# Rows of 264 columns in place of 258 for the split blocks of two graph layers

## The chip, the cores and the metric

The kernel runs on one core of one Trainium2 chip. The metric is the device time of one execution in microseconds (us). Before the change it is 1027.18 us, the median of three runs (1027.15 to 1027.28).

The core's engines work side by side and wait for one another by semaphores: PE (TensorE) multiplies matrices and writes into PSUM, DVE (VectorE) and ACT (ScalarE) work on vectors, POOL (GpSimd) and SP (SyncE) issue transfers here. PEld is PE's own loading of weights, which overlaps its matmuls.

## The reference, cut to what matters

`x` is 8192 x 128 in fp32, `adj` is 8192 x 8192 in int32 (0 or 1, symmetric, ones on the diagonal, about 1 in 256 set). Two layers follow one another, and both contract the whole adjacency matrix with a narrow matrix:

```python
def layer0(x, adj, weight, bias):
    a = adj.astype(x.dtype)
    x1 = a @ x / jnp.sum(a, axis=1, keepdims=True)
    return jnp.concatenate([x1, x], axis=1) @ weight + bias

def layer1(x, adj, W, a):
    h = jnp.einsum('ni,oi->no', x, W)
    e = (h @ a[:128])[:, None] + (h @ a[128:])[None, :]
    e = jnp.where(adj == 0, -jnp.inf, e)
    return jax.nn.softmax(e, axis=1) @ h

x = layernorm(x + layer0(x, adj, w0, b0))
x = layernorm(x + layer1(x, adj, W1, a1))
```

In the softmax the term of the row cancels, so layer 1 is a sum over the neighbours of `exp(e_j) * h_j`, divided by the sum of `exp(e_j)`: again adj times a matrix of 129 columns.

## The kernel before, in words

**Tiles and blocks.** The 8192 rows of adj are handled in 64 tiles of 128 rows, in 16 groups of four. A tile's 128 x 8192 entries come as four chunks of 1 MB (an indirect DMA of POOL, L1379, into the six slots of `adj_in`). ACT turns each chunk from int32 into one fp8 byte an entry (`edges`, L581), DVE transposes it in 32-bit words (`edgesT`, L943), and the result is the stationary operand of 64 matmuls, one for each block of 128 neighbours. Block n takes its weights from byte n modulo 4 of the words n // 4.

**The split blocks.** The moving operand is a narrow matrix in two halves of fp16: a high part of 129 columns (128 features and a count or weight) and a low part of what the high part lost. `parts0` holds it for layer 0 (high 0 to 127, the count column 128, low from column `LO` = 129 on), `parts1` for layer 1 (129 columns of each). Both are SBUF tensors of [128 partitions, 64 blocks, `XCOLS`], with `XCOLS` = 2 x 128 + 2 = 258, so blocks lie 516 bytes apart. In layer 0 a matmul streams columns 0 to 256 of a block (257 columns), in layer 1 all 258.

**The contraction.** `contract` (L387 to L392; the matmul is recorded as L391) walks over the blocks of a list and accumulates them in one PSUM bank:

```python
            rows = words.bitcast(fp8).rearrange("p (b i c) -> p b c i", i=P, c=BYTES)
            cols = moving.shape[2]
            for n in blocks:
                done = eng.matmul(bank[:, 0:cols], rows[:, n // BYTES, n % BYTES, :], moving[:, n, :],
                                  start=(n == first), stop=(n == last))
```

All its lists begin at a multiple of four and have a multiple of four blocks.

**What runs when.** In the first part PE does for each tile t the 64 matmuls of `first_layer(t)` into `ps_agg`, then `hidden` (layer 1's features of tile t - 3, through DVE's norm, a transpose L760 and a small product L767), and from tile 12 on `second_layer_inline`: layer 1's sum over those blocks that are already made, 4 x (g - 1) blocks in group g, into `ps_part`. The tiles 12 to 23 also catch up for the groups 0 to 2 (`caught`, 8 or 12 blocks, `ps_small`). DVE packs the bits of two groups of tiles into one set of words (L958), which SP stores to DRAM with the inline sums. In the second part the words come back, DVE unpacks them (L1125), and `second_layer` does the blocks that were missing, for the 64 tiles in a folded order and in four banks in turn; DVE adds the stored sums, divides, adds x1, normalizes (L1182 to L1216), and SP stores the rows. A tile's matmuls of the first part wait for all four of its transposes (`s_tr`); the transposes of tile t wait until the matmuls of tile t - 2 have left `edgesT`; the conversion of a chunk waits for its DMA and for the transpose of four chunks ago; a load waits for the slot.

**Others that use the blocks.** ACT and DVE write `parts0` (L573, L917) before the first tile. Once for each group ACT writes the high part of `parts1` (L611) and DVE the low one (L1040). L1060 reduces `parts0` four times. While blocks of `parts1` aren't needed yet, its room serves as storage for packed words and caught sums (`late_blocks`, `c_words`, `c_part`, `c_lo`). A general path with fp32 matmuls (`g_mat` in the room of `parts1`, `agg`) is there for inputs outside the ranges that the fast path takes; a flag chooses it at run time, and with these inputs it isn't taken.

Of the kernel before, what the change touches and what calls it, by code (L numbers as in the profile page):

```python
# [8 lines left out]
def bass_two_graph_layers(  # L9
# [13 lines left out]
    fp32, fp16, fp8 = mybir.dt.float32, mybir.dt.float16, mybir.dt.float8e4  # L23
# [3 lines left out]
    N, F = x.shape  # L27
    P = 128
# [5 lines left out]
    NBLK = NB * BYTES  # L34
    TILES = N // P
    GROUP = 4
# [4 lines left out]
    QUARTERS = 4  # L41
    QBLK = NBLK // QUARTERS
    HCOLS = F + 1
    XCOLS = 2 * F + 2
    LO = F + 1
    COUNT = F
    FIRST_INLINE = 3
# [8 lines left out]
    def bands_of(g):  # L56

        return g - 1 if g >= FIRST_INLINE else 0

    def done_of(g):  # L60

        return bands_of(g) if g >= FIRST_INLINE else CAUGHT[g]
# [73 lines left out]
    with ctx:  # L136
        def sb(name, shape, dt):
            return ctx.enter_context(nc.sbuf_tensor(name, shape, dt))

        def ps(name):  # L140
            return ctx.enter_context(nc.psum_tensor(name, [P, 512], fp32))

        def sem(name):
            return ctx.enter_context(nc.semaphore(name))
# [3 lines left out]
        edgesT = sb("edgesT", [P, 2, TW], u32)  # L148
        packed = sb("packed", [P, 2, TW], u32)
        parts0 = sb("parts0", [P, NBLK, XCOLS], fp16)  # L150
        parts1 = sb("parts1", [P, NBLK, XCOLS], fp16)
        x_all = sb("x_all", [P, NBLK, F], fp32)
# [1 line left out]
        h_row = sb("h_row", [P, 2, GROUP, HCOLS], fp32)  # L154
        stray = sb("stray", [P, TW // CHECKS], u32)
        agg_lo = sb("agg_lo", [P, HCOLS], fp32)
        agg = sb("agg", [P, F], fp32)
        part_lo = sb("part_lo", [P, HCOLS], fp32)
        zsum = part_lo
        z = sb("z", [P, 2, F], fp32)  # L160
        xT_late = sb("xT_late", [P, GROUP, P], fp32)
        catT = xT_late[:, 0:2, :].rearrange("p c i -> p (c i)")
        x1T = sb("x1T", [P, P], fp32)
# [27 lines left out]
        part_in = adj_flat[:, 4 * TW:4 * TW + 5 * GROUP * HCOLS].bitcast(fp32).rearrange("p (s n) -> p s n", s=5)  # L191
        y_out = edges[:, :, :, :].rearrange("p h r j -> p (h r j)").bitcast(fp32)\
            .rearrange("p (s c f) -> p s c f", s=4, c=GROUP)
        words_of_turn = [edgesT[:, 0, :], edgesT[:, 1, :], packed[:, 1, :], packed[:, 0, :]]


# [8 lines left out]
        c_words = late[:, 0:ends[0]].rearrange("p (k w) -> p k w", k=2)  # L205
# [2 lines left out]

        g_adj = adj_flat[:, 0:N]
        g_rows = x_all[:, :, :].rearrange("p n f -> p (n f)")  # L210
        g_mat = parts1[:, :, :].rearrange("p n f -> p (n f)").bitcast(fp32).rearrange("p (n f) -> p n f", f=HCOLS)
        g_e = parts0[:, :, :].rearrange("p n f -> p (n f)").bitcast(fp32)[:, 0:N]
        g_blockT = edgesT[:, 0, 0:8 * P].bitcast(fp32).rearrange("p (s i) -> p s i", s=2)
        g_x = xT_late[:, 2, :]
# [5 lines left out]
        ps_part = ps("ps_part")  # L220
# [5 lines left out]
        sums = [ps_agg[0], ps_agg[1], ps_part, ps_y]  # L226
        ps_caught = ps_small
# [82 lines left out]
        s_csum = sem("caught_summed")  # L310
# [48 lines left out]
        def wait(eng, semaphore, count):  # L359
            if not isinstance(count, int) or count > 0:  # L360
                eng.wait_ge(semaphore, count)
# [25 lines left out]
        def contract(eng, bank, words, moving, blocks, first, last):  # L387
# [5 lines that stand above are left out]
            return done  # L393
# [293 lines left out]
        def _(pe):  # L687
# [81 lines left out]
            def second_layer_inline(t):  # L769
                bands = bands_of(t // GROUP)  # L770
                pe.wait_ge(s_lo1, bands)
                wait(pe, s_partk, t - EARLY)
                contract(pe, ps_part, edgesT[:, t % 2, :], parts1, range(0, bands * GROUP), 0, bands * GROUP - 1)\
                    .then_inc(s_part, 1)

            def caught(i):
                blocks = GROUP * CAUGHT[i // GROUP]
                if i == 0:
                    pe.wait_ge(s_shift, 1)
                pe.wait_ge(s_cunp, i + 1)  # L780
                wait(pe, s_ckept, i)
                contract(pe, ps_caught, c_words[:, i % 2, :], parts1, range(blocks), 0, blocks - 1).then_inc(s_csum, 1)

            def second_layer(u, blocks):
                first = GROUP * done_of(turns[u] // GROUP)
                last = contract(pe, sums[u % 4], words_of_turn[u % 4], parts1, blocks, first, NBLK - 1)
                if blocks[-1] == NBLK - 1:
                    last.then_inc(s_sum1, 1)

            for t in range(TILES):  # L790
                if on(t, 3):
                    transpose_x1(t - 3)
                if late_group(t) is not None:
                    late_transpose_x(late_group(t))
                first_layer(t)
                if on(t, 3):
                    hidden(t - 3)
                if late_group(t) is not None:
                    late_dense_self(late_group(t))
                if inline(t):  # L800
                    second_layer_inline(t)
                if catching(t):
                    caught(t - CATCH)
                if t == 7:
                    pe.wait_ge(s_max0, 1)
                    pe.transpose(ps_small[0:1, 0:P], gate[:, 7:8], ident[:, :]).then_inc(s_max0T, 1)
                if t == 8:
                    pe.wait_ge(s_neg, 1)
                    pe.matmul(ps_small[:, 0:1], ones[0:1, :], verdict[0:1, 2:3], start=True, stop=True)\
                        .then_inc(s_bc, 1)  # L810
# [5 lines left out]
            pe.wait_ge(s_z, TILES - 1)  # L816
            transpose_x1(TILES - 3)
            second_layer(0, range(FIRST, FIRST + 8))
            hidden(TILES - 3)
            transpose_x1(TILES - 2)  # L820
            second_layer(0, range(FIRST + 8, FIRST + 16))
            hidden(TILES - 2)
            transpose_x1(TILES - 1)
            second_layer(0, range(FIRST + 16, FIRST + 24))
            hidden(TILES - 1)
            second_layer(0, range(FIRST + 24, READY))
# [13 lines left out]
            for u in range(3, TILES):  # L840
# [3 lines left out]
                if u == VERDICT:  # L844
                    pe.wait_ge(s_gate, 1)
                    for c in range(3):
                        last = pe.transpose(ps_small[0:1, c * P:(c + 1) * P], gate[:, c:c + 1], ident[:, :])
# [582 lines left out]
```

## Time and profile before

| | before |
|---|---|
| median of three runs | 1027.18 us |
| the profiled execution's own time | 1027.01 us |
| its span, first to last instruction | 1025.1 us |
| PE busy | 995.8 us (97%), 8783 matmuls |
| of these L391 | 8192 |
| PEld busy | 871.9 us (85%) |
| DVE busy | 696.8 us (68%) |
| ACT busy | 606.9 us (59%) |
| POOL busy | 282.2 us (28%) |
| moved by DMA | 301.84 MB, mean 294 GB/s |
| mean granted TensorE clock | 0.991 of full speed |

Busy time is a union: two overlapping matmuls of one engine count once, so the busy time of PE says that something was in it, not how fast it went. [...] The share of the DMA engines is the time of the packets against 16 engines' span; at about 1 they are full. "Idle before" with a name behind it is the wait of the engine just ahead of an instruction and who ended it.

### The profile page before, as it was taken

The page shows a single profiled execution, that of the slowest core. Times are in us where ns is not written, and L with a number is a line of the kernel's source. Part 1 is how long each engine was busy: PE and PEld are TensorE (multiplying, and loading weights), DVE is VectorE, ACT ScalarE, POOL GpSimd, SP SyncE. Part 2 cuts the span into 40 slices and gives each one's busy share as a digit, 9 for nine tenths or more (in the row PEclk, how much of TensorE's full clock was granted, in tenths as well). Part 3 has the DMA queues.
Part 4 walks back from the last instruction along what each step waited for, and adds up shares of the span by engine and source line. Part 5 has one row for each costly group of instructions (what it writes and reads, how often), then busy time and mean ns, then how long its engine had stood idle before and what let it go on. Part 6 is the DMA issues. An engine that isn't in the chain of part 4 may idle for free.

```text
span 1025.1 us, 22096 instructions
## 1 busy us (share of the span) xinstructions
PE 995.8 (97%) x8783; PEld 871.9 (85%) x8783; DVE 696.8 (68%) x1654; ACT 606.9 (59%) x618; POOL 282.2 (28%) x275
## 2 busy tenths in 40 slices
PE   7899999999989999999999999999999999999996
PEld 6788778888878887888888888888888888888885
DVE  2688878988777776876767665655555765665564
ACT  3988899978879788887868676756430000000000
POOL 4345444343434443443323332322000000000000
PEclk8999999999999999999999999999999999999999
DMA  9999999999999999999999999999240111222101
GB/s 274 413 420 420 421 420 420 420 420 421 420 422 416 420 419 419 417 420 421 387 369 354 406 332 344 344 323 316 87 145 14 58 65 56 88 89 89 37 19 34
DMA packets 51130, 301.84 MB, mean 294 GB/s; under 512 B 6608, under 2 KB 7888, under 8 KB 18000
## 3 DMA queue, kind: packets, MB, share of 16 engines
q0 software_dynamic: 37344, 270.03, 66.1%
q1 hardware_dynamic: 12848, 29.60, 8.5%
q8 instruction: 72, 1.18, 0.5%
q10 hardware_dynamic: 832, 0.75, 0.3%
q14 instruction: 34, 0.28, 0.1%
HBM read 286.56 MB, written 13.80 MB: 293 GB/s over the span
## 4 chain that ended last, share of the span: by engine, by line
PE 61%; DMA 28%; ACT 6%; issue 3%; POOL 1%; DVE 1%; ACTq 0%; DVEq 0%; POOLq 0%
PE ps_agg L391 33%; DMA adj_in<-in_adj_dram,chunk 28%; PE ps_part L391 22%; ACT edges L581 5%; PE ps_y L391 4%; PE ps_h L767 1%; POOL adj_in L1379 0%; POOL x_all L425 0%; ACT parts L573 0%; PE ps_x1T L760 0%; DVE packed L958 0%; ACT L597 0%; DVE edgesT L943 0%; ACT partial L568 0%; ACT x1T L587 0%
## 5 line engine op out<-in xcount | busy, mean ns | idle before, releaser
L391 PE MATMUL ps_agg<-parts,edgesT 128*128 128x257 f16 (+1 forms) x5248 | 604.5, 274 | 11.2 <-DVE edgesT L943 9.9
L391 PEld LDWEIGHTS ps_agg<-parts,edgesT 128*128 128x128 fp8e4 x5248 | 513.3, 98 | 88.7 <-DVE edgesT L943 12.0
L581 ACT ACTIVATE edges<-adj_in 128x2048 fp8e4<-128x2048 int32 x256 | 480.5, 1904 | 54.2 <-DMA adj_in<-in_adj_dram,chunk 52.0
L1379 POOL DMA_INDIRECT adj_in<-in_adj_dram,chunk x256 | 277.1, 1083 | 431.1 <-ACT edges L581 420.2
L943 DVE STREAM_TRANSPOSE edgesT<-edges 128x512 uint32<-128x512 uint32 x256 | 167.3, 690 | 60.8 <-ACT edges L581 60.1
L391 PE MATMUL ps_part<-parts,edgesT 128*128 128x258 f16 x1664 | 194.6, 273 | 0.0
L391 PEld LDWEIGHTS ps_part<-parts,edgesT 128*128 128x128 fp8e4 x1664 | 162.7, 98 | 22.7
L650 ACT ACTIVATE std<-mean_var,eps 128x1 f32<-128x1 f32 x64 | 18.9, 295 | 234.1 <-DVE mean_var L1203 234.1
L958 DVE SCALAR_TENSOR_TENSOR packed<-edgesT,packed 128x2048 uint32<-128x2048 uint32 x48 | 109.9, 2290 | 0.7
L391 PE MATMUL ps_part<-parts,packed 128*128 128x258 f16 x780 | 90.2, 273 | 0.0
L391 PEld LDWEIGHTS ps_part<-parts,packed 128*128 128x128 fp8e4 x780 | 76.2, 98 | 11.0
L1015 DVE TENSOR_SCALAR part_lo<-ps_part 128x129 f32<-128x129 f32 x52 | 15.1, 290 | 86.4 <-PE ps_part L391 86.4
L592 ACT ACTIVATE h_row<-ps_h 128x129 f32<-128x129 f32 x64 | 17.2, 269 | 64.5 <-PE ps_h L767 58.9
L391 PE MATMUL ps_y<-parts,packed 128*128 128x258 f16 x372 | 44.2, 273 | 0.0
L1182 DVE TENSOR_TENSOR part_lo<-ps_agg,adj_in 128x129 f32<-128x129 f32 x32 | 9.3, 291 | 50.4 <-PE ps_agg L391 50.4
L587 ACT ACTIVATE x1T<-ps_x1T 128x128 f32<-128x128 f32 x64 | 17.2, 268 | 40.1 <-PE ps_x1T L760 40.1
L391 PEld LDWEIGHTS ps_y<-parts,packed 128*128 128x128 fp8e4 x372 | 36.4, 98 | 5.2
L965 DVE SCALAR_TENSOR_TENSOR stray<-packed,stray 128x1024 uint32<-128x1024 uint32 x32 | 39.1, 1222 | 0.2
L1182 DVE TENSOR_TENSOR part_lo<-ps_part,adj_in 128x129 f32<-128x129 f32 x16 | 4.7, 293 | 32.6 <-PE ps_part L391 32.6
L767 PE MATMUL ps_h<-w1T,x1T 128*128 128x129 f32 x128 | 24.7, 275 | 0.7 <-ACT x1T L587 0.7
L979 DVE RECIPROCAL rcount<-ps_agg 128x1 f32<-128x1 f32 x64 | 9.2, 144 | 23.5 <-PE ps_agg L391 22.1
L985 DVE SCALAR_TENSOR_TENSOR agg_lo<-ps_agg,rcount,x_all 128x128 f32<-128x128 f32 x64 | 22.5, 351 | 2.3
(120 smaller groups left out, 670.8 us busy)
## 6 DMA issues: line engine op xcount, KB each, us to landing
adj_in<-partial_sums SPq DMA_DIRECT2D x16, 258.0 KB, 5.8
adj_in<-in_adj_dram,chunk POOLq DMA_INDIRECT x256
out_dram<-edges SPq DMA_DIRECT2D x60, 64.0 KB, 3.2
partial_sums<-partial SPq DMA_DIRECT2D x13, 258.0 KB
adj_in<-packed_adj SPq DMA_DIRECT2D x3, 832.0 KB, 5.5
packed_adj<-parts SPq DMA_DIRECT2D x2, 1024.0 KB
x_all<-in_x_dram POOLq DMA_DIRECT2D x6, 256.0 KB
x_all<-in_x_dram SPq DMA_DIRECT2D x6, 256.0 KB
```

The costliest lines, as they stand in the source:

```text
L391: done = eng.matmul(bank[:, 0:cols], rows[:, n // BYTES, n % BYTES, :], moving[:, n, :], start=(n == first), stop=(n == last))
L581: act.activation(edges[:, r // 2, r % 2, :], adj_in[:, m % SLOTS, :], ACT.Copy, scale=EDGE[t % GROUP], saturate=False).then_inc(s_conv, 1)
L587: act.activation(x1T[:, :], ps_x1T[:, 0:P], ACT.Copy).then_inc(s_x1Tc, 1)
L592: act.activation(h_row[:, t // GROUP % 2, t % GROUP, :], ps_h[:, 0:HCOLS], ACT.Copy).then_inc(s_hc, 1)
L650: act.activation(std[:, u % 2:u % 2 + 1], mean_var[:, u % 2, 1:2], ACT.Sqrt, bias=eps[:, :])\
L767: pe.matmul(ps_h[:, 0:HCOLS], x1T[:, :], w1T[:, 0:HCOLS], start=True, stop=True).then_inc(s_h, 1)
L943: dve.transpose(dst[:, r], src).then_inc(s_tr, 1)
L958: dve.scalar_tensor_tensor(word, bits, every_byte(KEPT[c] | FOREIGN), word, ALU.bitwise_and, ALU.bitwise_or).then_inc(s_pack, 1)
L965: dve.scalar_tensor_tensor(stray[:, :], packed[:, g % 2, part * width:(part + 1) * width], every_byte(FOREIGN), stray[:, :], ALU.bitwise_a ...
L985: dve.scalar_tensor_tensor(agg_lo[:, 0:F], ps_agg[t % 2][:, LO:LO + F], rcount[:, :], x_all[:, t, :], ALU.mult, ALU.add).then_inc(s_aglo, 1)
L1015: dve.tensor_scalar(part_lo[:, :], ps_part[:, LO:LO + HCOLS], BIT_SCALE[c], None, ALU.mult)\
L1379: pool.indirect_dma_start(adj_in[:, m % SLOTS, :], None, adj_chunks, bass.IndirectOffsetOnAxis(chunk[:, 0:1], 0), element_offset=first_row ...
```

## The change

Each block takes 264 columns of fp16 in SBUF, 528 bytes, in place of 258, 516 bytes. The columns that are written and read are the same: layer 0 already sliced 257 of them, layer 1 gets the view `weighted_rows` of the first 258. Both arrays grow by 64 x 6 x 2 = 768 bytes a partition. To make room the tile `agg`, used by the general path alone, becomes a view of `z`; the general path's `g_mat` cuts its view of `parts1` to the length it needs.

```diff
-    XCOLS = 2 * F + 2
+    XCOLS = 2 * F + 8
@@
-        agg = sb("agg", [P, F], fp32)
         part_lo = sb("part_lo", [P, HCOLS], fp32)
         zsum = part_lo
         z = sb("z", [P, 2, F], fp32)
+        agg = z[:, 1, :]
@@
+        weighted_rows = parts1[:, :, 0:2 * HCOLS]
@@
-        g_mat = parts1[:, :, :].rearrange("p n f -> p (n f)").bitcast(fp32).rearrange("p (n f) -> p n f", f=HCOLS)
+        g_mat = parts1[:, :, :].rearrange("p n f -> p (n f)").bitcast(fp32)[:, 0:NBLK * HCOLS]\
+            .rearrange("p (n f) -> p n f", f=HCOLS)
@@
-                contract(pe, ps_part, edgesT[:, t % 2, :], parts1, range(0, bands * GROUP), 0, bands * GROUP - 1)\
+                contract(pe, ps_part, edgesT[:, t % 2, :], weighted_rows, range(0, bands * GROUP), 0, bands * GROUP - 1)\
@@
-                contract(pe, ps_caught, c_words[:, i % 2, :], parts1, range(blocks), 0, blocks - 1).then_inc(s_csum, 1)
+                contract(pe, ps_caught, c_words[:, i % 2, :], weighted_rows, range(blocks), 0, blocks - 1).then_inc(s_csum, 1)
@@
-                last = contract(pe, sums[u % 4], words_of_turn[u % 4], parts1, blocks, first, NBLK - 1)
+                last = contract(pe, sums[u % 4], words_of_turn[u % 4], weighted_rows, blocks, first, NBLK - 1)
```

## Rows read from the trace of the kernel before

**Rows 1.** The page's 40 slices: PE's busy tenths, and GB/s of DMA.
```profile
PE   7899999999989999999999999999999999999996
...
GB/s 274 413 420 420 421 420 420 420 420 421 420 422 416 420 419 419 417 420 421 387 369 354 406 332 344 344 323 316 87 145 14 58 65 56 88 89 89 37 19 34
```

**Rows 2.** Waits, 100 to 409 us: total us, times, longest us.
```profile
ACT edges L581 <- DMA adj_in<-in_adj_dram,chunk: 42.3, 70, 2.3
...
PE ps_agg L391 <- DVE edgesT L943: 9.9, 9, 3.0
```

**Rows 3.** Waits of PE, 409.3 to 1025 us, all of them.
```profile
PE ps_h L767 <- ACT x1T L587: 0.7, 1, 0.7
```

**Rows 4.** Windows: us; PE, PEld, DVE, ACT, POOL busy (instructions); clock; DMA share, GB/s.
```profile
104.00:409.00 305.00, 295.54 (x2598) 257.53 (x2598) 241.44 (x492) 261.53 (x242) 132.55 (x117) 0.99 1.01 420
409.00:1017.00 608.00, 607.18 (x5425) 531.18 (x5423) 385.65 (x1036) 265.18 (x296) 103.81 (x103) 1.00 0.59 220
```

**Rows 5.** Timeline of PE, first layer of tiles 26 and 34: start, us, [idle before].
```profile
302.79 8.97 PE L391 MATMUL ps_agg<-parts,edgesT 128*128 128x257 f16 x64 [2.99 <-DVE edgesT L943]
...
386.93 7.34 PE L391 MATMUL ps_agg<-parts,edgesT 128*128 128x257 f16 x64 [0.93 <-DVE edgesT L943]
```

**Rows 6.** The chain in order of time, tiles 36 to 38: start us, us, what.
```profile
409.22 7.34 PE ps_agg L391 x64
...
420.47 7.16 PE ps_agg L391 x64
...
431.54 7.16 PE ps_agg L391 x64
```

**Rows 7.** The chain again, the contraction's last matmuls.
```profile
1012.96 4.04 PE ps_y L391 x36
```

**Rows 8.** Windows, instructions of L391 alone: us, PE busy (matmuls), clock, DMA.
```profile
0.00:409.10 409.10, 332.66 (x2864) 0.98 1.01 410
409.23:1017.00 607.77, 604.53 (x5328) 1.00 0.59 220
```

**Rows 9.** Start-to-start windows, 257 columns: class 0's first, sums of classes 0, 1, 2.
```profile
476.56:476.67 0.11, 0.11 (x3) 1.00 0.55 225
...
sum 8.18, PE 8.18; mean PE 0.11
...
sum 8.47, PE 8.47; mean PE 0.11
...
sum 8.45, PE 8.45; mean PE 0.11
```

**Rows 10.** The same, 258 columns, sums of classes 0, 1, 2 (3 equals 2).
```profile
sum 4.81, PE 4.81; mean PE 0.11
...
sum 4.98, PE 4.98; mean PE 0.11
...
sum 4.95, PE 4.95; mean PE 0.11
```

**Rows 11.** Timeline of ACT and DVE: two conversions of chunks, tile 37's last transpose.
```profile
406.50 1.91 ACT L581 ACTIVATE edges<-adj_in 128x2048 fp8e4<-128x2048 int32 x1 [0.33 <-DMA adj_in<-in_adj_dram,chunk]
...
408.99 1.91 ACT L581 ACTIVATE edges<-adj_in 128x2048 fp8e4<-128x2048 int32 x1 [0.40 <-DMA adj_in<-in_adj_dram,chunk]
...
419.31 0.71 DVE L943 STREAM_TRANSPOSE edgesT<-edges 128x512 uint32<-128x512 uint32 x1 [1.09 <-ACT edges L581]
```

**Rows 12.** Windows, all engines, a stretch of the second part (columns as in rows 4).
```profile
800.00:900.00 100.00, 100.00 (x896) 87.31 (x894) 64.46 (x247) 7.96 (x27) 0.00 (x0) 1.00 0.21 69
```

**Rows 13.** Groups by line and shape, others that use the blocks: busy us, mean ns.
```profile
L1040 DVE TENSOR_TENSOR parts<-h_row,parts 128x516 f16<-128x516 f32 x16 | 11.0, 690 | 1.3 <-ACT parts L611 1.3
...
L1060 DVE TENSOR_REDUCE x_big<-parts 128x16 f32<-128x2048 f16 x4 | 9.1, 2279 | 0.0
```

**Rows 14.** Groups of PEld: L391's weight loads into ps_agg.
```profile
L391 PEld LDWEIGHTS ps_agg<-parts,edgesT 128*128 128x128 fp8e4 x5248 | 513.3, 98 | 88.7 <-DVE edgesT L943 12.0 <-issue 1.9
```

**Rows 15.** Windows, inside tile 26's run of 64 (columns as in rows 4).
```profile
303.87:307.27 3.40, 3.40 (x18) 2.37 (x17) 2.90 (x5) 2.81 (x4) 3.10 (x2) 0.50 1.02 422
```

## The prediction

> **What bounds the kernel now.** I read the page's slices first. Until about the 20th the DMA moves some 420 GB/s and PE, the matrix engine, is near full; after that the rate falls away and PE alone stands at 9 tenths [rows 1]. A faster matmul is worth something only where PE sets the time, so the first thing to find is where that begins. The waits tell: between 100 and 409 us ACT waited 42.3 us, 70 times, for adjacency chunks to land, and PE 9.9 us, 9 times, for the transposes that follow [rows 2]. From 409.3 us on PE waited once, 0.7 us [rows 3]. The stage table agrees: from 104 to 409 us a DMA share of 1.01 at 420 GB/s, with PE idle for 9.5 us; from 409 to 1017 us a share of 0.59, and PE busy for 607.18 of 608 us [rows 4]. PE's own rows show the join. Tile 34 still begins after 0.93 us of waiting for a transpose [rows 5]; tile 36 begins at 409.22 us, and from there the chain runs through PE, 64 first-layer matmuls and the inline part of each tile, without another engine in it [rows 6]. The last matmul ends at 1017.00 us; the 8 us behind it are vector work and the last stores [rows 7], which the change does not touch.
>
> **What one matmul costs, by block.** The change is about the moving operand of L391, block n of parts0 or parts1. With 258 columns a block begins 516 bytes after the one before, so if the array begins at a multiple of 16 bytes, blocks 0, 4, 8, ... do too, and the other three of each four are off by 4, 8 and 12. Does that cost time? Durations don't tell, since matmuls overlap: three of them touch each stretch of 0.11 us [rows 9]. The pace does. In the five runs of 64 first-layer matmuls from 476.56 us on I measured from each matmul's start to the next one's, apart by n modulo 4; each answer has 75 stretches (15 to a run), and its last line sums them [rows 9]. Blocks 0 modulo 4: 8.18 us / 75 = 109.1 ns. The others: 8.47 us, and twice 8.45, or 112.9, 112.7 and 112.7 ns. Four runs of 48 second-layer matmuls (258 columns) from 604.51 us on give 44 stretches a class, 4.81 us, 4.98 and twice 4.95, or 109.3, 113.2, 112.5 and 112.5 ns [rows 10]. So three matmuls of four take 3 to 4 ns longer than the one that begins on a 16-byte boundary, alike in both arrays. Blocks 4, 8 and 12 are off a multiple of 64 bytes by 16, 32 and 48 and are in the quick class, so 16 is enough.
>
> **The change part by part.**
> 1. All blocks aligned. If each takes the time of the quick class, four of 257 columns take 4 x 8.18 / 75 = 436.3 ns in place of 33.55 / 75 = 447.3, 2.7 ns less for each; four of 258 take 4 x 4.81 / 44 = 437.3 in place of 19.69 / 44 = 447.5, 2.6 less. I use 2.65. Of L391's matmuls 5328 lie where PE sets the time [rows 8]: 5328 x 2.65 = 14.1 us.
> 2. The 2864 touched before 409.1 us [rows 8]: 7.6 us less work on PE, taken at nothing. DMA hides it, with a share of 1.01 [rows 4] and the same bytes to move; PE then waits longer in tiles 7 to 36. If that cover were absent, the part would be worth its 7.6 us.
> 3. What is late next. The tightest place is the beginning of the PE stretch. A tile with 96 matmuls has a period of 11.07 us (420.47 to 431.54 [rows 6]) and will have 10.8. Chunks are converted 2.49 us apart as they land (406.50, 408.99 [rows 11]), 9.96 us for a tile's four; the stores share the engines, by the code 1 MB of packed words for 8 tiles and 258 KB of sums for 4, at 420 GB/s another 0.3 and 0.2 us a tile. 10.4 stays below 10.8, and each later group of tiles has four matmuls more. Tile 37's last transpose ends at 420.02 us [rows 11], and its matmuls begin some 0.3 us later, so of tile 36's 0.26 us some 0.2 comes through: I take off 0.1 us. In the last part DVE is busy for 64.46 us of 100 in which PE is for all 100 [rows 12]; with PE 2.4% shorter that is 66, and no wait forms.
> 4. The longer stride for the others who write and read the blocks: on DVE 16 subtractions of 690 ns and four reductions of 2279 ns [rows 13], on ACT as many copies as subtractions, and the making of the first array. Each handles the same elements in the same runs. The nearest row for what alignment does is the matmul's 3.5 of 112.7 ns, 3%; on these 20 us it is 0.6 us either way, and all of it lies beside DMA or PE, so 0.
> 5. The agg tile of its own goes, and the general path's names change. That path leaves no instruction in the trace. No wait and no instruction is added on the path that runs. Both arrays grow by 64 x 12 = 768 bytes a partition, a multiple of 16, so parts1 stays as aligned as parts0.
>
> [...]
>
> **The sum.** 14.1 - 0.1 = 14.0 us. The profiled execution has a span of 1025.1 us and a time of 1027.01 us, 0.17 under the median of 1027.18 us. 1027.18 - 14.0 = 1013.2 us.
>
> **The rivals.**
> A. The pace follows something other than the block's start, and the change does nothing: 1027.2 us. Period four belongs to the weights too: block n takes byte n modulo 4 of every word as its weight, and a weight load, 98 ns of each 112 [rows 14], is never far from deciding. Against it: the quick stretch begins with matmul 0 modulo 4. If the weights of byte 0 loaded quickly, the stretch ahead of that matmul would be the quick one, and it is 112.7 ns. A second form of A: what counts is how many 16-byte lines a block touches. From an offset of 0, 4, 8 or 12 its 514 bytes touch 33 lines alike ((12 + 514) / 16 = 32.9), and aligned they still do. Against it: by such a count there would be one class, and the rows have two. [...] Chance of A 7%.
> B. Starts are recorded one matmul late or early, so the quick class is not that of offset 0, and aligned blocks get 112.7 ns. Then the change takes away the one quick matmul in four: (4 x 112.7 - 447.4) / 4 = 0.85 ns each, x 5328 = 4.5 us, 1031.7 us, slower. It decides as soon as the shift is one. Against it: offsets 4 or 12 would be the quick ones, with no reason. Chance 4%.
> C. PE's earlier readiness frees slots sooner, and the stretch before 409 us shrinks by up to 7.6 us more: 1005.6 us. Against it: 420 GB/s through the stretch and no slice far below [rows 1, 4]. Chance 4%; that 1 to 3 us of it come is likelier.
> [...]
>
> **How the numbers follow.** Forecast 85%: 1013.2 us. Its own range: a pace between 109.0 ns, the quickest class, and 110.0, if 0.8 of the 3.6 ns between the classes stays in a stream that has no slow matmuls among the quick; against 111.8 now that is 2.8 to 1.8 ns, x 5328 = 14.9 to 9.6 us, or 1012.3 to 1017.6 us. D lies inside, and up to 3 us of C puts the lower end at 1009.5. A, B and the full C, 15% together, stay outside: 1009.5 to 1017.5 us. A measurement of this kernel can tell about 0.2% (2 us) from no change: faster 0.89 (forecast and C), same 0.07 (A), slower 0.04 (B).
>
> **What would show it.** After the change: all four classes of stretches at 109 ns; 64 matmuls in 6.98 us in place of 7.16; PE's idle time between 104 and 409 us up from 9.5 to some 16 us; tile 36 still at 409 us, give or take 1; a period of 10.8 us behind it; the last matmul's end at 1003 us. It is wrong if the classes keep their difference (A), if all stand at 113 ns (B), or if PE waits for transposes behind 409 us and gives a part of the gain back to DMA or DVE.

## The result and the profile after

The changed kernel takes 1017.91 us (median of four runs, 1017.18 to 1018.53) against 1027.23 us before (median of four, 1027.15 to 1027.47), a ratio of 0.9909 with a 95% interval of 0.9891 to 0.9926. The forecast was 1013.2 us, 1009.5 to 1017.5. The direction and the place were right; the gain is 9.3 us where 14.0 were forecast, and the time lies 0.4 us above the range. Of all executions below one was slow, 1467.08 us at a granted clock of 0.66 in experiment 7; without it the median there is 1020.47 us in place of 1020.66.

The page's slices, as in [rows 1]: PE's busy tenths and the GB/s of DMA. The two stretches are as they were.

```profile
PE   6899889999999998999999999999999999999996
...
GB/s 270 407 415 421 420 419 420 421 420 420 421 420 417 421 421 420 418 415 419 394 389 357 412 341 351 336 340 325 124 108 45 49 57 81 89 89 89 31 26 34
```

The stage table, columns as in [rows 4]:

```profile
104.00:409.00 305.00, 290.44 (x2593) 256.97 (x2592) 241.28 (x492) 262.03 (x242) 134.67 (x117) 0.99 1.01 420
409.00:1009.00 600.00, 599.07 (x5443) 533.56 (x5441) 385.89 (x1037) 265.77 (x298) 105.46 (x103) 1.00 0.60 223
```

DMA still moves 420 GB/s up to 409 us. PE, idle for 9.5 us there before, is now idle for 14.6. Behind it PE is busy for all but 0.9 of 600 us. The waits of PE from 100 to 409 us (as [rows 2]) and from 409.3 us on (as [rows 3]):

```profile
PE ps_agg L393 <- DVE edgesT L945: 14.2, 10, 2.8
...
PE ps_h L769 <- ACT x1T L589: 0.7, 1, 0.7
```

No new wait has come up behind 409 us. The chain in order of time (as [rows 6, 7]; start us, us, what):

```profile
411.20 7.04 PE ps_agg L393 x64
...
422.09 7.04 PE ps_agg L393 x64
...
432.98 7.04 PE ps_agg L393 x64
...
1004.85 3.97 PE ps_y L393 x36
```

64 matmuls take 7.04 us in place of 7.16, 110.0 ns each, and a tile with 96 of them has a period of 10.89 us in place of 11.07. I had expected 6.98 and 10.8. The last contraction matmul ends at 1008.8 us.

The start-to-start stretches by n modulo 4 for the five runs of 64 first-layer matmuls from 477.27 us on, measured as in [rows 9]: the first stretch of class 0 and the sum of its 75.

```profile
477.27:477.38 0.11, 0.11 (x3) 1.00 1.43 596
...
sum 8.25, PE 8.25; mean PE 0.11
```

The sums of the other three classes are the same, 8.25 us, or 110.0 ns a stretch. So the difference between the classes is gone, as forecast. But they have not met at the 109.1 ns of the quick class: they have met 0.9 ns above it.

### The profile page after: what moved, and what is told of

Same layout as the page of the kernel before. It is cut to its first block, busy times and chain, and to the rows that moved or that the text cites. A ratio compares the mean times of both kernels' runs of the same rounds, so it can differ in the third digit from the quotient of the medians.

```text
span 1016.8 us, 22096 instructions
## 1 busy us (share of the span) xinstructions
PE 980.1 (96%) x8783; PEld 872.4 (86%) x8783; DVE 696.5 (69%) x1654; ACT 606.4 (60%) x618; POOL 285.1 (28%) x275
## 4 chain that ended last, share of the span: by engine, by line
PE 64%; DMA 23%; ACT 7%; issue 4%; DVE 1%; POOL 1%; ACTq 0%; DVEq 0%; POOLq 0%
PE ps_agg L393 35%; DMA adj_in<-in_adj_dram,chunk 23%; PE ps_part L393 23%; ACT edges L583 5%; PE ps_y L393 4%; PE ps_h L769 1%; POOL adj_in L1381 0%; DVE edgesT L945 0%; PE ps_x1T L762 0%; POOL x_all L427 0%; ACT L604 0%; ACT parts L575 0%; PE ps_y L729 0%; DVE packed L960 0%; ACT xT_late L562 0%
## 5 line engine op out<-in xcount | busy, mean ns | idle before, releaser
L393 PE MATMUL ps_agg<-parts,edgesT 128*128 128x257 f16 (+1 forms) x5248 | 594.4, 274 | 16.4 <-DVE edgesT L945 14.7
L1381 POOL DMA_INDIRECT adj_in<-in_adj_dram,chunk x256 | 280.1, 1094 | 425.1 <-ACT edges L583 414.0
L393 PE MATMUL ps_part<-parts,edgesT 128*128 128x258 f16 x1664 | 191.5, 273 | 0.0
L995 DVE SCALAR_TENSOR_TENSOR z<-ps_agg,rcount,agg_lo 128x128 f32<-128x128 f32 x64 | 22.5, 351 | 2.3
```

Source lines behind the costliest of these rows:

```text
L995: dve.scalar_tensor_tensor(z[:, t % 2, :], ps_agg[t % 2][:, 0:F], rcount[:, :], agg_lo[:, 0:F], ALU.mult, ALU.add).then_inc(s_z, 1)
L1381: pool.indirect_dma_start(adj_in[:, m % SLOTS, :], None, adj_chunks, bass.IndirectOffsetOnAxis(chunk[:, 0:1], 0), element_offset=first_row ...
```

## The experiments

The question was what made three of every four matmuls slow, and why a stream of "quick" ones takes 110.0 ns and not 109.1. Then: what the quicker matmuls before 409 us are worth, and where the last part of a microsecond is.

**1. PE alone, one set after the other.** A kernel of its own, each set a loop like this with its own offset, number of columns and distance:

```diff
+            for n in list(range(32)) * 2:  # off4_258
+                last = pe.matmul(banks[1][:, 0:258], rows[:, n // 4, n % 4, :], flat[:, n * 264 + 2:n * 264 + 2 + 258], start=(n == 0), stop=(n == 31))
```

> A kernel of its own: PE alone streams 17 sets of 64 matmuls (fp8 weights of 128 columns as in the kernel, fp16 moving blocks of constant values); it computes nothing of the reference and stores zeros. Sets differ in the block's offset (0, 2, 4, 8, 12 bytes), the columns (128 to 266), the distance of blocks (258 or 264 columns), and whether the weights' byte changes with n. [...] Theory W (weights): the sets with a fixed weight byte differ from those with a changing one, and offset changes nothing. Theory P (the prediction's step 1): offset sets 112.7 ns or more and a set of blocks 258 apart has a quick 109.1 ns class even so.

The timeline of PE: start us, us, line, shape. A set's pace is the distance from its start to the next set's, over 64. The rows are rounded to 0.01 us, which is 0.2 ns a matmul; where a pace below has another last digit than its row gives, it is from the trace's starts, which are kept in whole ns. The granted clock is 1.00 through all the sets.

```profile
26.68 7.20 PE L33 MATMUL bank<-blocks,words 128*128 128x258 f16 x64
33.72 7.20 PE L35 MATMUL bank<-blocks,words 128*128 128x258 f16 x64
40.76 7.20 PE L37 MATMUL bank<-blocks,words 128*128 128x258 f16 x64
47.80 7.20 PE L39 MATMUL bank<-blocks,words 128*128 128x258 f16 x64
54.84 7.26 PE L41 MATMUL bank<-blocks,words 128*128 128x258 f16 x64
61.93 7.33 PE L43 MATMUL bank<-blocks,words 128*128 128x258 f16 x64
69.10 7.32 PE L45 MATMUL bank<-blocks,words 128*128 128x258 f16 x64
76.26 7.20 PE L47 MATMUL bank<-blocks,words 128*128 128x258 f16 x64
...
90.33 7.15 PE L51 MATMUL bank<-blocks,words 128*128 128x256 f16 x64
97.32 7.20 PE L53 MATMUL bank<-blocks,words 128*128 128x257 f16 x64
104.36 7.26 PE L55 MATMUL bank<-blocks,words 128*128 128x260 f16 x64
111.45 7.36 PE L57 MATMUL bank<-blocks,words 128*128 128x264 f16 x64
118.66 7.42 PE L59 MATMUL bank<-blocks,words 128*128 128x266 f16 x64
```

Blocks 264 columns apart with a constant offset of 0, 4, 8 or 12 bytes (L33 to L39) have starts 7.04 us apart each: 110.0 ns, whatever the offset. Only an offset of 2 bytes (L41) costs 0.8 ns (7.09 us). Blocks 258 apart, with the weights' byte changing (L43) or fixed (L45), take 7.17 and 7.16 us, 111.9 ns. In L43 the stretches by n modulo 4 are 109.3, 113.1, 112.4 and 112.8 ns, the kernel's pattern without the kernel. So the weights are out (rival A's first form), and so is the reading behind the change: the start at a multiple of 16 bytes is not what counts. The number of 16-byte lines that a block touches (a line is 16 bytes that begin at a multiple of 16) is out too: 258, 260 and 264 columns touch 33 lines alike, and they take 110.0 (L33), 110.8 (L55) and 112.5 ns (L57). With offset 0, 256, 257 and 258, 260, 264, 266 columns were measured at 109.2, 110.0, 110.8, 112.5, 113.3 ns. All of them fit a formula, an estimate from these paces alone: (columns, made even, / 2 + 3) steps of 0.833 ns. The step is the growth from 256 to 266 columns, 4.17 ns for five pairs, and what 128 steps leave of the 109.16 ns at 256 columns is 2.5 ns, three steps. L47 (264 apart, fixed weights) takes 110.0 as well.

**2. The old distance, both arrays moved by 4 bytes.**

```diff
-        parts0 = sb("parts0", [P, NBLK, XCOLS], fp16)
+        room0 = sb("parts0", [P, NBLK * XCOLS + 8], fp16)
+        parts0 = room0[:, 2:2 + NBLK * XCOLS].rearrange("p (n c) -> p n c", c=XCOLS)
```

(the same for `parts1`)

> The kernel before, blocks 258 columns apart, with both arrays moved by 4 bytes: block 3 modulo 4 is now the one on a 16-byte boundary, the weights' byte stays with n. If the address decides: the quick start-to-start stretch moves from class 0 to class 3, and the time stays at 1027.2 us, within 1 us, since three of four are still off. If the weights decide (W): the quick stretch stays with class 0. If only the stretch behind a slow one is shown short: it moves too, with a sum of 447.5 ns for four either way.

1027.31 us, a ratio of 0.9997 (0.9987 to 1.0007). The sums of the 75 stretches of classes 0, 2 and 3 (class 1 has the sum of class 0), measured as in [rows 9] from 477.30 us on:

```profile
sum 8.45, PE 8.45; mean PE 0.11
...
sum 8.46, PE 8.46; mean PE 0.11
...
sum 8.19, PE 8.19; mean PE 0.11
```

The short stretch has moved to class 3, whose blocks are now on the 16-byte boundary. The address decides, in this kernel as well. So reading the classes as a matter of address was right, and only that.

**3. The new distance, both arrays moved by 8 bytes.** The edit of experiment 2 on the changed kernel, with 4 columns in place of 2.

> The changed kernel, blocks 264 columns apart, with both arrays moved by 8 bytes: no block begins on a 16-byte boundary. [...] If the distance of 528 bytes, not the start, brought the gain: 110.0 ns too, 1017.9 us.

1017.99 us, 0.9908 (0.9892 to 0.9925): the changed kernel's time, though no block begins at a multiple of 16 bytes. So the start at a multiple of 16 bytes, by which I had read the profile, is refuted here as well. A row of its chain:

```profile
442.93 7.04 PE ps_agg L395 x64
```

**4. PE alone again, by the order of the blocks.** What was left was something between one matmul and the next.

> PE alone again, 18 sets of 64 matmuls on constant values, zeros stored, nothing of the reference computed. Open after the first runs: a constant offset of 4, 8 or 12 bytes costs nothing (110.0 ns), 258 apart and in order costs 111.9. Theory N (neighbours): a matmul is slow when its block begins in the 16-byte line in which the block before ended. Theory C (change): a matmul is slow when its offset within 16 bytes differs from that of the one before. Sets: 258 apart in steps of five blocks: N 110.0, C 111.9. In steps of four blocks (offset stays for eight): both 110.0 or, C, some 110.2. Backwards: N 110.0 or 111.9, C 111.9. 264 apart with the offsets 0, 4, 8, 12 in turn, no line shared: N 110.0, C 111.9. 266 apart: N 110.0, C 111.9. 264 columns from offset 4, 264 apart, line shared at a constant offset: formula's 112.5 by C, more by N. The same block again and again: 110.0 by both.

```profile
27.43 7.33 PE L33 MATMUL bank<-blocks,words 128*128 128x258 f16 x64
34.59 7.21 PE L35 MATMUL bank<-blocks,words 128*128 128x258 f16 x64
41.64 7.20 PE L37 MATMUL bank<-blocks,words 128*128 128x258 f16 x64
48.68 7.22 PE L39 MATMUL bank<-blocks,words 128*128 128x258 f16 x64
55.73 7.20 PE L41 MATMUL bank<-blocks,words 128*128 128x258 f16 x64
62.77 7.20 PE L43 MATMUL bank<-blocks,words 128*128 128x258 f16 x64
...
83.90 7.53 PE L49 MATMUL bank<-blocks,words 128*128 128x264 f16 x64
91.27 7.27 PE L51 MATMUL bank<-blocks,words 128*128 128x258 f16 x64
98.37 7.24 PE L53 MATMUL bank<-blocks,words 128*128 128x258 f16 x64
105.45 7.35 PE L55 MATMUL bank<-blocks,words 128*128 128x258 f16 x64
112.64 7.23 PE L57 MATMUL bank<-blocks,words 128*128 128x256 f16 x64
119.70 7.15 PE L59 MATMUL bank<-blocks,words 128*128 128x256 f16 x64
126.69 7.20 PE L61 MATMUL bank<-blocks,words 128*128 128x258 f16 x64
```

L33, blocks 258 apart and in order: 7.16 us, 111.9 ns. The same blocks in steps of five (L35, the offset changes every time), of four (L37) and backwards (L39): 7.05, 7.04 and 7.05 us, 110.0 to 110.3 ns. Blocks 264 apart with the offsets 0, 4, 8 and 12 in turn (L41): 7.04 us, 110.0. So a change of offset costs nothing either (theory C falls), and neither does the layout: only neighbours that follow each other cost. L49 is the mirror: a constant offset of 4 bytes, but 264 columns, so that every block begins in the line in which the last one ended: 7.37 us, 115.1 ns, 2.6 more than the 112.5 of the same columns in experiment 1. One rival is left, that a block pays for lying right behind the last one, whatever the lines. L59 settles it: 256 columns in blocks 256 apart leave no byte between them, but each begins a line of its own, and the pace is 109.1 ns, that of 256 columns 264 apart. Theory N holds: **a matmul costs some 2.1 to 2.6 ns more where its block begins in the 16-byte line in which the block before it ended.** 258 apart, that is three of four (block n + 1 begins in a line of its own only if it begins on the boundary): 3 x 2.6 / 4 = 1.9 ns on average. Other sets fit too. Blocks of 256 columns 258 apart share a line in two of four cases and take 110.4 ns (L57), 1.2 over the 109.2; 262 apart (L53) it is one of four and 110.5 ns. 260 apart (L51) it is two of four and 111.0 ns, 2.1 ns for each such block and not 2.5; why it is less there stays open. L55 (259 apart, 112.4 ns) mixes shared lines with the odd offsets that L41 of experiment 1 found to cost 0.8 ns.

**5. The old layout in another order.**

```diff
-            for n in blocks:
+            ordered = sorted(blocks, key=lambda n: (n % BYTES, n))
+            for n in ordered:
```

(start and stop flags follow the new first and last block)

> The kernel before, blocks 258 columns apart, with one edit: the contraction takes a list's blocks with n modulo 4 = 0 first, then 1, 2 and 3, so that the offset stays the same for a quarter of the list and no two neighbours follow each other. If N or C holds, the pace is 110.0 ns with three changes in a list (0.1 ns more on average by C) and the time is that of the changed kernel, 1018 us, though nothing is aligned. If the layout itself is what counts, 1027.4 us.

1017.87 us, 0.9908 (0.9892 to 0.9925). The kernel before gets the whole gain without a byte of SBUF more, by taking each list's blocks four apart. A row of its chain:

```profile
443.38 7.04 PE ps_agg L392 x64
```

**6. Two distances between.** `XCOLS = 2 * F + 4` and `2 * F + 6` in the changed kernel.

> The changed kernel with blocks 260 columns (520 bytes) apart, offsets 0 and 8 in turn. If a matmul pays where its block begins in the line in which the block before ended, every second one pays (516 bytes end at 516, the next begins at 520, both in line 512; the one after begins at 1040, a line of its own): PE alone gave 111.0 ns, so 0.85 ns less than 111.87 for 5328 matmuls: 4.5 us, 1022.6 us. If what counts is a start at a multiple of 16, every second is still off: 110.0 + 2.5 / 2 = 111.25, 1023.8 us; at a multiple of 8: 1017.9 us.

> The changed kernel with blocks 262 columns (524 bytes) apart, offsets 0, 12, 8, 4 in turn: three of four begin off a multiple of 16 bytes, as before the change, but only one of four begins in the line in which the block before ended. By the shared line, with PE alone at 110.5 ns: 1.35 ns x 5328 = 7.2 us less, 1019.9 us. By the start at a multiple of 16 bytes, or by a change of offset between neighbours: as before the change, 1027.2 us.

1022.85 us (0.9955, 0.9939 to 0.9972) and 1019.59 us (0.9926, 0.9909 to 0.9942). The 2.5 ns in the first expectation is 4/3 of the 1.87 ns that three slow matmuls of four add on average. With three, two, one and none of four blocks in a shared line the times are 1027.2, 1022.9, 1019.6 and 1017.9 us. At 262 three of four starts are off 16 bytes, as before the change, yet most of the gain is there. The steps between the four times (4.4, 3.3 and 1.7 us) are not equal, as the price of a shared line wasn't in experiment 4; the expectations took the paces measured there. A row of the chain of each, 260 first; 110.9 and 110.5 ns a matmul:

```profile
443.01 7.10 PE ps_agg L393 x64
```

```profile
441.84 7.07 PE ps_agg L393 x64
```

**7. One array at a time.** `XCOLS` of 264 for `parts1` alone, then for `parts0` alone.

> The change for layer 1's array alone (264 columns apart), layer 0's stays at 258. If the gain is the pace behind 409 us, 3536 of the 5328 matmuls there get it: 3536 x 1.9 = 6.6 us, so 1020.6 us, and tile 36 begins at 409 to 411 us. If the changed kernel's later tile 36 (411.0 against 409.2 us) comes from PE idling more before it, it comes less here, since 2304 of the 2864 matmuls before 409 us keep their pace: 409.2 to 410 us. If it comes from the layout (x_all and what follows moved by 768 bytes in place of 1536 minus agg's 512), it is here as well.

> The change for layer 0's array alone; layer 1's stays 258 apart. 1792 of the 5328 matmuls behind 409 us get 1.9 ns less: 3.3 us, 1024.1 us; with the 6.9 us measured for layer 1's array alone (expected 6.6) the two parts add up to the whole 9.5 us. If the parts are not additive (a cover that opens only when both are quicker), more or less than 3.3 +- 0.8 us.

1020.66 us (0.9933, 0.9913 to 0.9952) and 1024.05 us (0.9969, 0.9957 to 0.9982), against 1027.57 and 1027.15 us of the kernel before beside them: 6.9 us (7.1 by 1020.47) and 3.1 us. The matmuls' numbers behind 409 us give 6.6 and 3.3. The parts add up to 10.0 to 10.2 us against the whole's 9.3, alike within their intervals (4.9 to 8.9 and 1.8 to 4.4 us), so this alone can't exclude that something else in the change costs some tenths of a us. Tile 36 begins at 409.7 and 410.8 us in their profiles; see the last part of the next section.

**8. Quick matmuls on one side of tile 36 only.** Experiment 5's order, for the calls from tile 36 on, and for those of tiles 0 to 35. `tile[0]` is set to t in the first part's loop over the tiles and stays at 63 in the second part. The second kernel has `< 36`. Rival D in the expectations is a fall of the granted clock behind a longer wait of PE that makes tile 36 late. In the kernel before it stands in tile 26: 2.99 us of waiting, then a clock of 0.50 and 8.97 us for the 64 matmuls, where tile 34 took 7.34 [rows 5, 15].

```diff
-            ordered = sorted(blocks, key=lambda n: (n % BYTES, n))
+            ordered = sorted(blocks, key=lambda n: (n % BYTES, n)) if tile[0] >= 36 else list(blocks)
```

> The kernel before, blocks 258 apart; the blocks are taken by n modulo 4 only from tile 36 on, where PE sets the time. 5328 matmuls at 110.0 in place of 111.87 ns: 10.0 us, 1017.2 us. If the whole edit's 1017.9 us holds a loss of about 0.7 us by PE idling more before tile 36 and falling to half clock (rival D), this kernel lacks that loss: 1017.2. If there is no such loss and the 9.3 us is what 5328 matmuls give here, or the quicker early matmuls give something themselves: 1017.9 or more.

> The mirror of the last: the blocks are taken by n modulo 4 only in tiles 0 to 35. 2864 matmuls get 1.87 ns less, 5.4 us of work. If DMA hides it (step 2 of the prediction): 1027.2 us, up to 0.7 us more by rival D. If slots come free sooner (rival C): up to 5.4 us less, 1021.8 us.

1017.90 us (0.9906, 0.9891 to 0.9922) and 1027.29 us (1.0001, 0.9992 to 1.0010). All of the gain is behind tile 36; the 2864 matmuls before it are worth nothing (-1.0 to 0.8 us by the interval). PE's wait for transposes from 100 to 409 us in the second kernel, against 9.9 us in [rows 2]:

```profile
PE ps_agg L394 <- DVE edgesT L948: 13.4, 12, 3.4
```

PE waits longer, and that is all. Rival C falls, up to 0.8 us of it. The first kernel was expected at 1017.2 us if rival D took 0.7 us of the whole edit; it didn't get there, so D's price doesn't show in the median. Nor does a price of the layout: this kernel has the old layout and the changed kernel's time.

**9. Filling the long waits.** The changed kernel with 12 transposes of the identity ahead of tiles 26 and 34:

```diff
+                if t in (26, 34):
+                    for _ in range(12):
+                        pe.transpose(ps_catT[:, 0:P], ident[:, :], ident[:, :])
```

> The changed kernel with 12 transposes of the identity into an idle bank, some 1.3 us of PE work, ahead of the first-layer matmuls of tiles 26 and 34, where PE waited 2.2 and 2.8 us for a transpose. If the fall to half clock behind the long wait costs: no fall in tile 34, and 0.3 to 0.7 us less than 1017.9. If the fall is hidden by the DMA's pace as well: 1017.9 us.

1017.27 us (0.9903, 0.9888 to 0.9918; 1017.13 to 1017.97), 0.6 us under the changed kernel's 1017.91, whose runs reach from 1017.18 to 1018.53. The two overlap, and the kernel before differs from run to run by as much, so I can't say that filling helps. In its profile the 12 transposes take 1.47 us each time, from the first start to the last end; tile 34 has a granted clock of 1.00, but tile 26 still has one of 0.59 from 303.9 to 307.2 us, and its run takes 8.77 us up to its 63rd matmul:

```profile
303.40 8.77 PE L393 MATMUL ps_agg<-parts,edgesT 128*128 128x257 f16 x63 [2.10 <-DVE edgesT L951]
```

## Why the prediction was wrong, point by point

- **What bounds the kernel, and from where.** Right. Tile 36 is where PE takes over, nothing before it counts (experiment 8), and no wait forms behind it.
- **Step 1, the price of one matmul.** This is the step that failed, twice. First the size. I took the start-to-start stretch of the quick class, 109.1 ns, as the price of an aligned matmul, and so 2.65 ns as the gain. The runs show 110.0 ns and a gain of 1.87. The stretch between two recorded starts is not the price of one matmul. L41 of experiment 4 shows it: no block there shares a line, a round of four takes 4 x 110.0 ns, and yet its stretches by n modulo 4 are 110, 112, 109 and 109 ns. Only the sum over the round is sound, and it can't be split into prices without a stream in which all are alike: 4 x 110.0 + 3 x 2.5 = 447.5 ns is what a round of four takes [rows 10: 19.69 / 44 = 447.5]. How the 109.1 and 112.7 to 112.9 ns of the classes come about is not shown. That makes 5328 x 1.87 = 10.0 us in place of 14.1, which is 4.1 of the 4.7 us by which the forecast missed.
- **Step 1, the cause.** I wrote that 16 bytes "is enough", as if the start were what matters. Experiments 1, 3, 4 and 6 show that it is the line shared with the block before. In this layout the two come to the same, so the direction was right by luck of the layout, not by the mechanism.
- **Step 2, DMA hides the early part.** Right (experiment 8): taken at nothing and worth nothing. The work saved there was 5.4 us (2864 x 1.87), not 7.6, and PE's idle time rose to 14.6 us, not 16.
- **Step 3, what is late next.** Right: no wait behind tile 36, and its own step is worth 0.2 us (11.09 us to tile 37 before, 10.9 after).
- **Steps 4 and 5.** Right as far as can be told: experiment 5 has the changed kernel's time without the longer stride and without the move of `agg`.
- **The rivals.** A's first form is refuted by experiments 1 and 2, its second by the 258, 260 and 264 columns of experiment 1 (33 lines alike, 110.0, 110.8 and 112.5 ns). B is refuted by 110.0 ns where it had 112.7; it was near the fault in one point, that a class's stretch is not its matmul's own price. C is refuted. D, the lower clock behind a longer wait, happened in the profiled execution, in tile 34. After a wait of 2.79 us tile 34 had a granted clock of 0.50 (window, columns as in [rows 4]) and its 64 matmuls took 8.52 us (chain):

```profile
388.20:391.50 3.30, 2.69 (x13) 1.92 (x14) 3.06 (x9) 1.75 (x1) 0.94 (x1) 0.50 1.00 420
```

```profile
388.81 8.52 PE ps_agg L393 x64
```

  It had a price there. The last transpose of tile 36 ended at 410.28 us (timeline of DVE):

```profile
409.57 0.71 DVE L945 STREAM_TRANSPOSE edgesT<-edges 128x512 uint32<-128x512 uint32 x1 [1.09 <-ACT edges L583]
```

  Before the change tile 36's first matmul began 0.06 us behind that end (409.16, then 409.22 us); here it began at 411.03, 0.7 us behind it, since PE had not waited once from tile 34's late and slow run on and was itself what tile 36 waited for. In the profiles of experiments 3, 5 and 9 PE is early enough and waits 0.3 to 0.6 us for that transpose, so the 0.7 us belong to this execution.

- **The rest, 0.6 us.** In the profiled pair, tile 36 begins at 411.03 us against 409.22, and from there to the end it is 605.75 us against 615.84: 10.1 us gained, 1.8 given back ahead of it. Of that 1.8, 0.7 is D's, as above. The other 1.1 goes with the start of the execution, where PE waited longer for x (before, then after):

```profile
PE ps_x1T L698 <- DMA x_all<-in_x_dram: 4.6, 1, 4.6
```

```profile
PE ps_x1T L700 <- DMA x_all<-in_x_dram: 7.4, 1, 7.4
```

  In the other kernels' profiles this wait is 5.1 to 7.4 us and tile 36 begins between 408.8 and 410.8 us, mostly the later the longer the wait, with either layout and either pace. That is scatter between executions, not a cost of the change that these runs show. It doesn't close the account: by their medians the changed kernel and those of experiments 3, 5 and 8 gained 9.3, 9.6, 9.3 and 9.2 us against the kernel before beside them; each interval holds the 10.0, but none reaches it. The last two have the old layout, and the last (the first kernel of experiment 8) has the old pace before tile 36, so neither the stride nor the early matmuls explain the missing 0.4 to 0.8 us; where they are stays open. The range failed by 0.4 us, since I had put its upper end at a pace of 110.0 ns, the true one, with no room behind it for either.

## What to carry to other kernels

Where matmuls stream neighbouring blocks one after another, see that a block doesn't begin in the 16-byte line in which the last one ended: space the blocks, or take them in another order, which costs no memory (here 110.0 ns a matmul in place of 111.9 by either way). That is shown here for fp16 blocks of 256 to 264 columns with fp8 weights. Take the pace of a stream from whole rounds of its pattern; the difference between two classes of start-to-start stretches shows that there is a pattern, not what either class costs. And find first the stretch where that engine sets the time: of 8192 matmuls 5328 counted here.

## What the runs showed of the hardware

- A matmul whose moving fp16 block begins in the 16-byte line in which the one before it ended takes some 2.1 to 2.6 ns longer: 111.9 against 110.0 ns with three of four such, 111.0 with two of four at a distance of 260 columns, 115.1 against 112.5 with all. Blocks of 256 columns without a byte between them, each of which begins a line, take 109.1 ns, as against 109.2 for those 264 columns apart. A constant offset of 4, 8 or 12 bytes costs nothing at 258 columns (110.0 ns each), one of 2 bytes 0.8 ns (110.8). Reading on into new lines showed no cost of its own: from 258 to 260 columns, both 33 lines, the pace grows by 0.8 ns, and from 264 to 266, 33 and 34 lines, by 0.8 ns too (experiment 1).
- At a granted clock of 1.00 the pace of these matmuls, each with its weight load, was 109.2, 110.0, 110.8, 112.5 and 113.3 ns at 256, 258, 260, 264 and 266 columns, which fits my estimate of (columns, made even, / 2 + 3) steps of 0.833 ns (experiment 1). 257 columns take the 110.0 ns of 258.
- The distance between two recorded starts is not one matmul's price: in a stream whose rounds of four take 440 ns the single stretches were 109 to 112 ns (L41 of experiment 4).
